# A vision tower's embedding, attention, norms and dispatch cut into five tiles of 128 tokens

**Trace summary.** How to read it: one execution, slowest core, us unless ns; L and a number is a source line. 1 busy time by engine, 2 the same in 40 slices (tenths; PEclk the granted TensorE clock), 3 DMA queues, 4 the chain that set the end, 5 groups by cost and what they waited for, 6 DMA issues and landing times.

```text
span 508.5 us, 7636 instructions
## 1 busy us (share of the span) xinstructions
PE 366.7 (72%) x2861; PEld 268.7 (53%) x2861; DVE 223.3 (44%) x562; ACT 117.8 (23%) x265; POOL 94.6 (19%) x140
## 2 busy tenths in 40 slices
PE   5868994077777765665665898799696449999990
PEld 4746783054544442223333454476475249998990
DVE  2264667986111110001002858999997432212113
ACT  1023431023111110001010148465903002121210
POOL 4004332713000000002500000110014123343320
PEclk9979998577889898878788898799899659999997
DMA  8999400000999999999993000000000596999903
GB/s 330 435 428 429 203 2 2 0 0 17 392 423 434 426 426 433 427 428 426 429 374 76 14 22 0 0 1 1 1 0 1 185 301 195 278 268 268 280 25 120
DMA packets 19479, 108.07 MB, mean 213 GB/s; under 512 B 3580, under 2 KB 10492, under 8 KB 15228
## 3 DMA queue, kind: packets, MB, share of 16 engines
q1 hardware_dynamic: 16812, 103.89, 53.8%
q0 software_dynamic: 1536, 3.15, 2.2%
q10 hardware_dynamic: 1104, 0.67, 0.4%
HBM read 103.47 MB, written 3.78 MB: 211 GB/s over the span
## 4 chain that ended last, share of the span: by engine, by line
PE 41%; DMA 21%; DVE 21%; issue 7%; ACT 6%; SPq 2%; POOL 1%; DVEq 0%; POOLq 0%; ACTq 0%
DMA ring<-in_w1q_dram 7%; PE ps L1426 7%; DMA ys_dram<-ar 6%; DVE ring L947 5%; PE ps L1262 5%; DMA ring<-rows_in,ring 5%; PE ps L1248 4%; PE ps L1438 4%; PE ps L1115 3%; DVE ring L940 3%; PE ps L1137 2%; SPq L318 2%; PE ps L1156 2%; DVE ar L725 1%; PE ps L1174 1%
## 5 line engine op out<-in xcount | busy, mean ns | idle before, releaser
L1262 PE MATMUL ps<-ring,ar 128*32 128x192 f32 x768 | 46.4, 406 | 25.1 <-ACT ar L582 16.5
L1248 PE MATMUL ps<-ring,ar 128*32 128x384 f32 x384 | 41.4, 571 | 15.0 <-DMA ring<-in_w1q_dram 13.1
L1262 PEld LDWEIGHTS ps<-ring,ar 128*32 128x32 f32 x768 | 32.6, 134 | 35.6 <-DMA ring<-in_w2q_dram 14.3
L1426 PE MATMUL ps<-ring 128*128 128x128 f32 x384 | 47.8, 283 | 0.0
L1426 PEld LDWEIGHTS ps<-ring 128*128 128x128 f32 x384 | 46.6, 200 | 0.0
L876 DVE TENSOR_TENSOR ar<-ps,b 128x384 f32<-128x384 f32 x16 | 8.9, 557 | 65.0 <-PE ps L1252 65.0
L1355 PE MATMUL ps<-ring,cst 128*128 128x288 f32 x96 | 29.4, 456 | 8.3 <-DVE ring L953 8.3
L1438 PE MATMUL ps<-ring 128*128 128x192 f32 x192 | 33.7, 326 | 0.0
L881 DVE COPY ar<-ps 128x192 f32<-128x192 f32 x16 | 5.7, 358 | 61.8 <-PE ps L1262 61.8
L1248 PEld LDWEIGHTS ps<-ring,ar 128*32 128x32 f32 x384 | 14.4, 123 | 33.9 <-issue 33.6
L580 ACT ACTIVATE ar<-ps 128x384 f32<-128x384 f32 x16 | 7.8, 490 | 103.7 <-PE ps L1248 103.7
(11 more groups left out here) (239 smaller groups left out, 624.9 us busy)
## 6 DMA issues: line engine op xcount, KB each, us to landing
ring<-in_w1q_dram SPq DMA_DIRECT2D x16, 2304.0 KB, 27.4
ring<-in_w2q_dram SPq DMA_DIRECT2D x16, 2304.0 KB, 30.4
ring<-in_f_dram SPq DMA_DIRECT2D x32, 576.0 KB, 7.4
ring<-in_patches_dram SPq DMA_DIRECT2D x3, 576.0 KB, 5.8
ring<-in_scan_w_dram SPq DMA_DIRECT2D x1, 1531.5 KB, 22.3
ys_dram<-ar SPq DMA_DIRECT2D x64, 12.0 KB, 22.6
rows_in<-ring SPq DMA_DIRECT2D x2, 480.0 KB, 3.5
hw<-in_half_w_dram SPq DMA_DIRECT2D x1, 840.0 KB, 8.9
```

The costliest lines, as they stand in the source:

```text
L1248: ins = mm(ps[s % 2][32 * j:32 * j + 32, 0:NFT * 128], XSq[s % 2][:, a, c, :], w1s[s][:, a, c, fh * NFT * 128:(fh + 1) * NFT * 128], start ...
L1262: ins = mm(ps[4 + s % 2][32 * q:32 * q + 32, 0:D], hg[:, t, g0:g0 + 2, :].rearrange("p g b -> p (g b)"), w2s[s][:, q, fh * NFT + t, :], st ...
L1426: ins = mm(ps[bank + 2 * (b % 2)][:, c * 128:(c + 1) * 128], f1s[b][:, k, f * 128:(f + 1) * 128], slT[b % 2][:, k, :], start=(k == 0), sto ...
```

**Starting point.**

| | before |
|---|---|
| time, median of 3 | 507.01 us |
| profiled execution: its time, its span | 510.38 us, 508.5 us |
| busy TensorE, VectorE, ScalarE, GpSimd | 72%, 44%, 23%, 19% |
| embedding matmuls (line 1115), 96 instructions | 6.67 us on, busy 17.33 us |
| from 60 to 70 us: TensorE busy, data moved | 9.25 of 10 us, 2 GB/s |
| from 90 to 100 us: TensorE busy, VectorE busy | 0.00 of 10 us, 9.48 of 10 us |
| weights of the experts, 32 transfers | 2304.0 KB each, mostly at 420 to 434 GB/s |

**Computes.**

```python
h = einsum('bnd,ed->bne', patches, W_proj) + b_proj
h = h + L0_attn(layernorm(h)); h = h + L0_ffn(layernorm(h))
h = h + L1_attn(layernorm(h)); h = h + L1_ffn(layernorm(h))
def L0_attn(x):
    q, k, v = split(x @ w_qkv)                   # 12 heads of 16, 36 tokens an image
    attn = softmax(q @ k.T / sqrt(16))           # by image and head
    return layernorm((attn @ v) @ w_out + b_out) * ln_g + ln_b
def L0_ffn(x):
    logits = einsum('bmd,dn->bmn', l2norm(x), scale * l2norm(phi))
    d, c = softmax(logits, axis=1), softmax(logits, axis=2)
    xs = einsum('bmd,bmn->bnd', l2norm(x), d)    # dispatch
    ys = gelu(xs @ w1 + b1) @ w2 + b2            # 64 experts, 192 -> 768 -> 192
    return einsum('bnd,bmn->bmd', ys, c)
```

**Modification.** The first layer's tokens lie in five tiles of 128. The patches are loaded by tile, their weights in one transfer on ScalarE's queue. V is projected once for each tile in a permuted order of heads, stored to DRAM, and read back by key, three times onto the partitions; GpSimd masks it to block form. K's block form has two buffers. The outputs of attention are made with V as the stationary operand, so that they come out turned; two products with a constant block matrix give the sums of the weights in the same layout, and VectorE divides. The output projection, the norm, gain, offset, residual and row scaling run over five tiles on VectorE, but for the offset, which GpSimd adds early to the residual. The result is copied by DMA into the layout of eight tiles for the combine. The dispatch works with windows of images that overlap a tile. The fourth quad's load waits for the end of attention's reads. In the diff, `sp_`, `gp`, `act` and `pe` are the queues of SyncE, GpSimd, ScalarE and TensorE.

```diff
+            for t in range(TT):
+                sp_.dma_start(pat[:, :, 128 * t:128 * (t + 1)], patches[:, :, 128 * t:128 * (t + 1)]).then_inc(patch_loaded[t], 16)
+                if t == 0:
+                    sp_.dma_start(row[:, 0:1, :], rows[:, 0:1, :]).then_inc(row_loaded, 16)
             sp_.dma_start(hw[:, :, :], half_w).then_inc(hw_loaded, 16)
...
                 if s == RING - 1:
-                    sp_.wait_ge(embedded, NT)
+                    sp_.wait_ge(av_done, NT)
+                    sp_.wait_ge(vbd_ready, NT)
                 load_quad(s, s)
+            sp_.wait_ge(h1_ready, 1)
+            for t, at_row, tile, tile_row, m in pair_pieces():
+                sp_.dma_start(hA[at_row:at_row + m, t, :], h5[tile_row:tile_row + m, tile, :]).then_inc(h1_moved, 16)
...
-            def add_attention(g):
-                two = slice(2 * g, 2 * g + 2)
-                gp.wait_ge(an_ready, g // 2 + 1)
-                pool_link(nc.gpsimd.tensor_tensor(xn[:, two, :], xn[:, two, :], row[0:PAIR, R_LG:R_LG + 1, :].to_broadcast([PAIR, 2, D]), MULT))
-                pool_link(nc.gpsimd.tensor_tensor(xn[:, two, :], xn[:, two, :], row[0:PAIR, R_LB:R_LB + 1, :].to_broadcast([PAIR, 2, D]), ADD))
-                nc.gpsimd.tensor_tensor(hA[:, two, :], hA[:, two, :], xn[:, two, :], ADD).then_inc(h1_ready, 1)
...
+            def blocks(i):
+                if i >= 2:
+                    gp.wait_ge(scores_done, i - 1)
                 for g in range(2):
                     ins = nc.gpsimd.tensor_tensor(
-                        kbd[0:H, g, :, :],
-                        kT[:, g:g + 1, PAIR * t:PAIR * (t + 1)].to_broadcast([H, 6, PAIR]),
+                        kbd[i % 2][0:H, g, :, :],
+                        kT[:, g:g + 1, PAIR * i:PAIR * (i + 1)].to_broadcast([H, 6, PAIR]),
                         cst[0:H, C_HEAD:C_HEAD + 6].rearrange("p (h a) -> p h a", a=1).to_broadcast([H, 6, PAIR]), MULT)
                 ins.then_inc(kbd_ready, 1)
-            for g in range(NT // 2):
-                add_attention(g)
+            def values(j):
+                gp.wait_ge(vc_loaded[0 if j < 5 else 1], 48)
+                if j >= 2:
+                    gp.wait_ge(av_done, j - 1)
+                nc.gpsimd.tensor_tensor(
+                    vbd[j % 2][0:3 * L, :, :, 0:3 * HD].rearrange("p b g (r d) -> p (b g) r d", r=3),
+                    vc[0:3 * L, 2 * j:2 * j + 2, :].rearrange("p b (g a d) -> p (b g) a d", g=4, a=1).to_broadcast([3 * L, 8, 3, HD]),
+                    cst[0:3 * L, C_RM:C_RM + 3].rearrange("p (x r a) -> p x r a", x=1, a=1).to_broadcast([3 * L, 8, 3, HD]), MULT).then_inc(vbd_ready, 1)
+            gp.wait_ge(qk_by_act, 2)
+            gp.wait_ge(qk_by_dve, 2)
+            blocks(0)
+            blocks(1)
+            gp.wait_ge(xn_ready, TT)
+            gp.wait_ge(bias_loaded, 48)
+            nc.gpsimd.tensor_tensor(h5, h5, row[:, R_LB:R_LB + 1, :].to_broadcast([128, TT, D]), ADD).then_inc(resid_ready, 1)
+            values(0)
+            gp.wait_ge(qk_by_act, 4)
+            gp.wait_ge(qk_by_dve, 4)
+            for i in range(2, NT):
+                blocks(i)
+                values(i - 1)
+            values(NT - 1)
...
+            act.dma_start(wpa, w_patch).then_inc(w_patch_loaded, 16)
...
+            for n, (a, e) in enumerate(GROUPS):
+                for t in range(a, e):
+                    save_tile(0, t, t)
+                for t in range(a, e):
+                    act.wait_ge(v_done, t + 1)
+                    A(vS[:, t, :], ps[(5, 6, 7, 6, 7)[t]][:, 0:D], ACT.Copy).then_inc(v_saved, 1)
+                act.wait_ge(v_saved, e)
+                act.dma_start(v_dram[128 * a:128 * e, :].rearrange("(t p) d -> p t d", p=128), vS[:, a:e, :]).then_inc(v_stored, 16)
+                lo, hi = 128 * a, min(128 * e, T)
                 for c in (0, 2):
...
+                    act.wait_ge(qk_done, 4 * n + c + 1)
+                    A((qT if c < 2 else kT)[0:H, c % 2, lo:hi], ps[((0, 1, 2, 5), (3, 4, 0, 1))[n][c]][0:H, 0:hi - lo], ACT.Copy).then_inc(qk_by_act, 1)
+                act.wait_ge(v_stored, 16 * n + 16)
+                b0, b1_ = ((0, 10), (10, B))[n]
+                for r in range(3):
+                    act.dma_start(vc[L * r:L * (r + 1), b0:b1_, :], v_dram[L * b0:L * b1_, 64 * r:64 * (r + 1)].rearrange("(b l) c -> l b c", l=L)).then_inc(vc_loaded[n], 16)
+            def exponentials(i):
+                act.wait_ge(shifted, i + 1)
+                A(prob[i % 2], prob[i % 2], ACT.Exp, scale=HD ** -0.5).then_inc(exp_done, 1)
+            exponentials(0)
+            for i in range(NT):
                 if i + 1 < NT:
+                    exponentials(i + 1)
...
+            def weigh(j):
+                dve.wait_ge(av_done, j + 1)
+                both = ps[3 + j % 2][:, 0:4 * PAIR].rearrange("p (x k q) -> p x k q", x=2, k=2)
+                link(V.reciprocal(rden[j % 2], ps[3 + j % 2][:, 2 * PAIR:4 * PAIR]))
+                V.tensor_tensor(oT[:, :, PAIR * j:PAIR * (j + 1)], both[:, 0], rden[j % 2].rearrange("p (k q) -> p k q", k=2), MULT).then_inc(oT_ready, 1)
+            def measure_y(t):
+                dve.wait_ge(y_done, t + 1)
+                return V.bn_stats(bn[:, t, :], y_tile(t))
...
+            for t in range(2, TT):
+                ins = measure_y(t)
+            link(ins)
+            for t in range(TT):
+                ins = V.bn_aggr(mv[:, t, :], bn[:, t, :])
+            link(ins)
+            scales(128, 0, TT)
+            dve.wait_ge(bias_loaded, 48)
+            for t in range(TT):
+                ins = V.scalar_tensor_tensor(out=xa[:, t, :], in0=y_tile(t), scalar=mv[:, t, 0:1], in1=row[:, R_LG, :], op0=SUB, op1=MULT)
+            link(ins)
+            dve.wait_ge(resid_ready, 1)
+            for t in range(TT):
+                ins = V.scalar_tensor_tensor(out=h5[:, t, :], in0=xa[:, t, :], scalar=rs[3][:, t:t + 1], in1=h5[:, t, :], op0=MULT, op1=ADD)
+            ins.then_inc(h1_ready, 1)
+            dve.wait_ge(h1_ready, 1)
+            unit_rows(0, TT)
...
+            for _ in range(6):
+                mm(ps[6][:, 0:128], ones[:, :], ones[:, :], start=True, stop=True)
+            pe.wait_ge(w_patch_loaded, 16)
+            for t in range(TT):
+                pe.wait_ge(patch_loaded[t], 16)
+                for k in range(KP):
+                    ins = mm(ps[t][:, 0:D], pat[:, k, 128 * t:128 * (t + 1)], wpa[:, k, :], start=(k == 0), stop=(k == KP - 1))
+                ins.then_inc(embedded, 1)
...
+            for n, (a, e) in enumerate(GROUPS):
+                for t in range(a, e):
+                    turn_tile(0, t, t)
+                for t in range(a, e):
+                    pe.wait_ge(xT_ready, t + 1)
+                    if t >= 3:
+                        pe.wait_ge(v_saved, t - 1)
+                    for k in range(2):
+                        ins = mm(ps[(5, 6, 7, 6, 7)[t]][:, 0:D], xT5[:, k, 128 * t:128 * (t + 1)], hw[:, k, W_QKV + 2 * D:W_QKV + 3 * D], start=(k == 0), stop=(k == 1))
+                    ins.then_inc(v_done, 1)
...
+            def attend(j):
+                pe.wait_ge(pT_ready, j + 1)
+                pe.wait_ge(vbd_ready, j + 1)
+                if j >= 2:
+                    pe.wait_ge(oT_ready, j - 1)
+                for gh in range(2):
                     for b in range(2):
+                        for odd in range(2):
+                            g = 2 * gh + odd
+                            mm(ps[3 + j % 2][64 * odd:64 * odd + 64, gh * PAIR + b * L:gh * PAIR + (b + 1) * L], vbd[j % 2][:, b, g, :], pT[:, g, 64 * b:64 * b + L], start=True, stop=True)
+                for odd in range(2):
+                    weights = pT[:, odd:4:2, :].rearrange("p g (b q) -> p g b q", b=2)[:, :, :, 0:L]
+                    ins = mm(ps[3 + j % 2][64 * odd:64 * odd + 64, 2 * PAIR:4 * PAIR], cst[:, C_OB:C_OB + 64], weights, start=True, stop=True)
+                ins.then_inc(av_done, 1)
+            def project_out(t):
+                pe.wait_ge(oT_ready, (2, 4, 6, 8, 8)[t])
+                for k in range(2):
+                    ins = mm(y_tile(t), oT[:, k, 128 * t:128 * (t + 1)], hw[:, k, W_OUT:W_OUT + D], start=(k == 0), stop=(k == 1))
+                ins.then_inc(y_done, 1)
+            scores(0)
+            for i in range(NT + 1):
+                if i + 1 < NT:
+                    scores(i + 1)
+                if i >= 1:
+                    attend(i - 1)
+                if i < NT:
+                    turn_weights(i)
+                if i in (3, 5, 7):
+                    project_out((i - 3) // 2)
+            project_out(3)
+            project_out(4)
...
+            def dispatch(half, t, b0, b1_, first, last):
+                both, rest = (ps[b] for b in XS_BANKS[half])
+                n0, w0, n = b0 - half * HALF, b0 - FIRST_IMAGE[t], b1_ - b0
```

(248 more changed lines are left out.)

291 lines of the change are left out of this document (97 added, 194 removed).

**Predicted.** Attention was taken as bound by TensorE, the experts' weight stream by DMA. Terms for attention, the front, norms and dispatch: 507 - 12 - 5 - 6.5 - 1 = 482.5, taken as 484 us for unseen waits, range 475 to 494.

**After the run.** The kernel now needs 2.6% less time.

The changed kernel takes 495.52 us, the median of four runs (493.3 to 506.68), against 508.03 us in the same job before it. The ratio is 0.9738, with a 95% interval of 0.9691 to 0.9785: 12.5 us less, where 23 had been forecast, and 1.5 us above the range. One run at 506.68 us was disturbed; the ratio leaves it out.

A forecast was written before the change was run, and what follows sets the result against it.

The forecast's parts named there:

- the gain ahead of the first exponential: Before attention: less embedding and cheaper projections, minus 4 us of uncovered waits, net 5 us saved.
- the 4 us: Ahead of the first exponential: charge for ScalarE's uncovered waits on V's stores, beside a small transfer that took 5.5 us.
- Embedding: Ahead of the first exponential: 30 matmuls instead of 48 over 17.33 us, some 6.5 us less.
- The 5.5 us row: Profile row of a small transfer on ScalarE's queue, cited beside the 4 us charged for waits on V's stores.
- the wait in order: Ahead of the first exponential: ScalarE waits in order for each store of V; uncovered waits charged at 4 us.
- The strongest way to the other side: V's stores and reads queue among weights, 22.6 us twice on ScalarE, about 518 us; slower by over 2%: 0.03.
- the 1 us of the dispatch: Dispatch loses a memset and some small matmuls but turns more columns: 1 us saved.
- Attention: Bound by TensorE; a pair of images falls from 4.96 to 3.5 us, 8 x 1.46 = 12 us saved.
- The norms: Behind attention: one pass over five tiles without GpSimd steps, about 13 us instead of 20, 6 to 7 saved.
- What the front gains does reach the end: Experts' stretch, bound by DMA, starts as early as the experts start, so front gains reach the end.

**Why the prediction was wrong.**

**The main cause.** V, newly stored to DRAM and read back, travels while 14 MB of the experts' weights come in, and no product with V can begin before it is back. The first store, 288 KB, took 20.6 us to land, and the read behind it landed at about 52.4 us. With two of the three quads of weights held back until V had returned, that store took 6.5 us, the first exponential came at 39.44 us instead of 54.14, and the kernel took 480.5 us instead of 495.5. So the trip through loaded queues cost 15 us of the gain, and without that load the kernel lies inside the forecast range of 475 to 494 us.

**The step that failed** was the gain ahead of the first exponential. The prediction made it 5 us earlier than before: 6.5 us less embedding, a little less for the projections, and 4 us charged for the waits on V's stores that nothing covers, priced by a 5.5 us transfer of constants on ScalarE's queue. It came 7.8 us later (54.14 against 46.35). The term that was mis-sized is the 4 us: the first store alone left TensorE idle for 17.3 us. Embedding did what was forecast (its matmuls were busy 11.56 us instead of 17.33), and with the weights held back the first exponential came 6.9 us earlier than before the change. The 5.5 us row was the wrong one to read: that transfer was issued at 2.05 us, and the first weights of the experts at 5.75 us, so what it met were patches and other inputs, by estimate in rows of 6.6 KB at most (the largest transfer, 840 KB over 128 partitions), and hardly any weights of the experts. In the changed kernel the constants, now 117 KB, again land in 5.6 us, and V's store in 20.6.

**Why a store of 288 KB takes 20 us.** The DMA engines serve both queues, and what the store paid went mostly by rows and not by bytes. Over 16 engines it has 384 / 16 = 24 rows of 768 bytes for each, and a row of weights has 18 KB, about 0.69 us of one engine at 428 GB/s over 16. With the same bytes in a third of the rows, beside the same loads, the store took 10.6 us, so 0.63 us a row (two executions, one of each kind; with the store unchanged and only the reads moved to GpSimd it took 20.1 us). With the weights in rows of 2 KB on the same queue it took 7.8 us, and the kernel 486.8 us; that run also had fewer weights issued ahead of the store, so it agrees with a cost by rows without proving it. Of the 5.6 us that don't go with the rows some 2 may be what any such store takes (a store of 192 KB with no weights in flight took 2.0 us); no run explains the rest. The Trainium skill, "DMA: Bandwidth & Descriptors", section "Queues, rings and completion order", says that each DMA engine goes round the queues that it has work for and takes a packet of several descriptors from one before it turns to the next. The cost by rows agrees with turns of that kind; how many rows one turn takes, no run here shows.

**Not the wait in order.** The prediction had seen that ScalarE stands behind each store. With the reads moved to GpSimd and no such wait on ScalarE, the second group's projections ended at 32.2 us, TensorE idled from 36.2 to 57.96 us, and the time was 496.25 us. The stall of 17.3 us on TensorE, from 27.3 to 44.5 us, was only the place where the lateness of V showed.

**The strongest way to the other side was the one that happened, in half.** The prediction had named it, and had read a row that met the weights: stores of V that land like the expert outputs, in 22.6 us, twice, for 518 us. The first did (20.6 us); the second found the weights nearly through and took 5.0 us.

**The other terms held, but for the 1 us of the dispatch.**

- Attention, from the first exponential to the end of the last output projection: 83.13 - 46.35 = 36.8 us before, 78.84 - 54.14 = 24.7 us after; 12.1 us saved, 12 forecast. A pair took 5.31 / 2 = 2.66 us in the steady part (the scores' pieces of the chain at 64.28 and 69.59 us are two pairs apart), less than the 3.5 us forecast; the first pairs were slower. So the sum of 12 us came out right in part by luck, from a pair that was too dear and a slow start that was left out.
- The norms, from there to the first turning: 103.03 - 83.13 = 19.9 us before, 90.68 - 78.84 = 11.8 us after; 8.1 us saved, 6 to 7 forecast. Before, small instructions of VectorE took 0.65 to 0.91 us where they began beside one of GpSimd's additions or products, each ending within 0.03 us of that instruction's end, and 0.16 to 0.17 us elsewhere; the ten long ones cost some 6.6 us more than at 0.16. After, with no such step beside them, all but two take 0.17 us, and these two, 0.39 us each, began beside GpSimd's memsets. Two lines of the timeline before:

```profile
88.39 1.00 POOL L423 TENSOR_TENSOR hA<-hA,ar 72x384 f32<-72x384 f32 x1
88.58 0.83 DVE L704 TENSOR_TENSOR rs<-rs 72x4 f32<-72x4 f32 x1
```

- The dispatch: 18.6 us before, 18.5 us after; 0.1 us saved, 1 forecast.
- From the start of the experts to the end: 508.5 - 121.64 = 386.9 us before, 384.7 us after, 385.3 us with the quads held back. What the front gains does reach the end.

The sum of the front: 12.1 + 8.1 + 0.1 - 7.8 = 12.5 us, which is 121.64 - 109.17.

**What to carry to other kernels.**

A new trip through DRAM is to be priced from a transfer that met the same neighbours: look which queue is full in that stretch and how long its rows are, not only how big the new transfer is. A small store with many rows, beside bulk loads with long rows, paid here about one long row for each of its own; it helps to hold the bulk back while the trip lasts, if the bulk has slack (here DMA moved 3 GB/s from 60 to 70 us), or to cut the bulk into shorter rows (8.8 us here, against 15.0 for holding it back). Moving the wait to another engine doesn't help where the data itself is what is waited for.

**What the runs showed of the hardware that had not been expected.**

- A DMA issue can hold its engine for long. With V stored in longer rows, and the reads of 1080 rows still waiting in ScalarE's queue, the issue of the second store took 12.26 us there, where others on its queue took 0.3 to 0.6 us. Waiting reads alone don't make it so: in the changed kernel, and with the weights in rows of 2 KB, the same reads had not landed either, and that issue took 0.39 us. What decides it, no run shows.
- TensorE's clock, granted at 1.00 (2.4 GHz) from 20 to 30 us, was at 0.57 and 0.58, so mostly at 1.2 GHz, in the two stretches from 30 to 50 us; the engine had stood still from 27.3 to 44.5 us. The eight instructions of the second V projection then took 2.93 us, and 1.57 us where they followed at once, with the reads issued by GpSimd.
- VectorE's reciprocal of 128 x 144 values took 1.05 us, and the product over as many values 0.31 us; before, the reciprocal of 128 x 12 took 0.23 us. From the groups by line of the changed kernel, 55 to 80 us (busy, mean ns, idle before):

```profile
L852 DVE RECIPROCAL ar<-ps 128x144 f32<-128x144 f32 x8 | 8.4, 1050 | 1.2 <-PE ps L1257 1.1
...
L853 DVE TENSOR_TENSOR ar<-ps,ar 128x144 f32<-128x144 f32 x8 | 2.5, 307 | 0.3
```

Doing the sums on TensorE took a reduction from VectorE and gave it a longer reciprocal; it is 94% busy from 60 to 70 us.
